# Adding the two halves of an attention context with an accumulating transfer of GpSimd

**Trace summary.** The page is one execution under the profiler, slowest core; times in us unless marked ns, Lnnn a source line. Parts: engine busy times, 40 slices in busy tenths (PEclk is TensorE's granted clock), DMA queues, the critical chain, the costliest instruction groups (busy, mean ns, idle before and its releaser), DMA issues.

```text
span 1082.1 us, 14864 instructions
## 1 busy us (share of the span) xinstructions
PE 947.5 (88%) x5037; PEld 741.0 (68%) x5037; DVE 738.8 (68%) x1315; ACT 401.3 (37%) x733; POOL 373.6 (35%) x425
## 2 busy tenths in 40 slices
PE   2979999999999999899789788887989889975993
PEld 1835565566888876588678677776878768774771
DVE  7466877876127557523578798988889866763687
ACT  2201011111122210412557576666667646224450
POOL 4420000000400042003105796869567465105562
PEclk9989999999999999899999999999999999956997
DMA  7210000000110001458800334130230221623450
GB/s 238 78 39 1 1 1 0 1 1 1 40 39 1 1 4 75 144 160 263 224 1 2 77 92 118 63 96 18 68 82 11 84 73 41 253 76 117 137 157 16
DMA packets 25507, 78.29 MB, mean 72 GB/s; under 512 B 5323, under 2 KB 5331, under 8 KB 23140
## 3 DMA queue, kind: packets, MB, share of 16 engines
q1 hardware_dynamic: 20164, 63.58, 18.9%
q0 software_dynamic: 4080, 11.48, 3.5%
q10 hardware_dynamic: 1200, 2.40, 1.0%
HBM read 54.31 MB, written 22.62 MB: 71 GB/s over the span
## 4 chain that ended last, share of the span: by engine, by line
PE 68%; DVE 18%; ACT 6%; issue 3%; POOL 3%; DMA 0%; DVEq 0%; SPq 0%; ACTq 0%; POOLq 0%
PE psum L824 12%; PE psum L894 10%; PE psum L835 8%; PE psum L953 6%; PE psum L910 4%; PE psum L999 3%; DVE pr_l L1811 3%; PE psum L1020 3%; DVE piece_neg L1742 3%; PE psum L1021 3%; PE psum L1000 2%; PE psum L1042 2%; PE psum L1167 2%; PE psum L1038 2%; ACT psum L1238 2%
## 5 line engine op out<-in xcount | busy, mean ns | idle before, releaser
L689 POOL CAST pr_h<-pr 128x626 fp32r<-128x626 f32 (+3 forms) x160 | 143.0, 899 | 145.9 <-ACT pr L1333 143.0
L1742 DVE TENSOR_REDUCE piece_neg<-psum 128x1 f32<-128x626 f32 (+3 forms) x160 | 127.7, 804 | 43.4 <-PE psum L1000 42.6
L1811 DVE TENSOR_TENSOR pr_l<-pr,pr_h 128x626 fp32r<-128x626 f32 (+3 forms) x160 | 148.2, 931 | 12.8 <-POOL pr_h L689 12.3
L1333 ACT ACTIVATE pr<-psum 128x626 f32<-128x626 f32 (+3 forms) x160 | 110.8, 693 | 104.2 <-PE psum L1021 103.5
L700 POOL CAST w_h<-stage 128x2048 fp32r<-128x2048 f32 x8 | 15.2, 1906 | 332.0 <-PE psum L824 228.2
L1577 DVE TENSOR_SCALAR hot_src<-iota,edge_t 125x1280 bf16<-125x1280 f16 x177 | 100.8, 570 | 36.3 <-PE psum L894 19.1
L1238 ACT ACTIVATE psum<-psum,piece_neg 128x626 f32<-128x626 f32 (+3 forms) x160 | 119.9, 749 | 7.4 <-DVE piece_neg L1742 6.6
L894 PE MATMUL psum<-hot_src,hot_dst 125*128 125x512 bf16 x531 | 111.8, 353 | 8.6 <-DVE hot_dst L1579 8.6
L894 PEld LDWEIGHTS psum<-hot_src,hot_dst 125*128 125x128 bf16 x531 | 40.2, 99 | 76.7 <-DVE hot_dst L1579 51.2
L1042 PE MATMUL psum<-pr_l,val 128*64 128x314 f32 (+3 forms) x320 | 74.9, 316 | 9.8 <-DVE pr_l L1811 9.6
L999 PE MATMUL psum<-big 128*128 128x314 f32 (+1 forms) x200 | 65.1, 335 | 18.3 <-ACT psum L1238 12.2
(11 more groups left out here) (354 smaller groups left out, 2261.4 us busy)
## 6 DMA issues: line engine op xcount, KB each, us to landing
stage<-in_w_all SPq DMA_DIRECT2D x10, 1024.0 KB, 4.8
qk_dram<-big SPq DMA_DIRECT2D x32, 320.0 KB, 4.4
experts<-in_w_experts SPq DMA_DIRECT2D x8, 1024.0 KB, 8.7
big<-qk_dram SPq DMA_DIRECT2D x20, 320.0 KB, 8.5
stack_x<-qk_dram SPq DMA_DIRECT2D x12, 320.0 KB, 7.7
big<-qk_dram SPq DMA_DIRECT2D x5, 640.0 KB, 5.1
acc<-in_x SPq DMA_DIRECT2D x9, 256.0 KB, 4.3
x_dram<-acc SPq DMA_DIRECT2D x9, 256.0 KB
```

Source lines behind the costliest of these rows:

```text
L689: pool.tensor_copy(pr_h[0:r, i % DEEP, 0:w], pr[0:r, i % DEEP, 0:w]).then_inc(s_phi, 1)
L1333: act.activation(pr[0:r, i % DEEP, 0:w], o_[0:r, at0:at1], ACT.Exp).then_inc(drained["S"], 1)
L1742: dve.tensor_reduce(piece_neg[0:rows(a), h % 2, a, c:c + 1], o_[0:rows(a), at0:at1], AX.X, ALU.max, negate=True) \
L1811: dve.tensor_tensor(pr_l[0:r, i % DEEP, 0:w], pr[0:r, i % DEEP, 0:w], pr_h[0:r, i % DEEP, 0:w].bitcast(F32), ALU.subtract).then_inc(s_plo, 1)
```

**Old kernel.**

| | before |
|---|---|
| median of 3 runs | 1086.6 us (1084.5 to 1087.27) |
| profiled execution, its time | 1084.16 us |
| profiled execution, its span | 1082.1 us |
| busy TensorE / VectorE / ScalarE / GpSimd | 947.5 / 738.8 / 401.3 / 373.6 us |
| value passes of attention (first and last start) | 577.5 to 924.4 us |

**Task.**

```python
q = (x @ Wq + bq).reshape(B, S, NH, dh)
k = (x @ Wk + bk).reshape(B, S, NH, dh)
v = (x @ Wv + bv).reshape(B, S, NH, dh)
scores = jnp.einsum('bqhd,bkhd->bhqk', q, k) / jnp.sqrt(jnp.float32(dh))
attn = jax.nn.softmax(scores, axis=-1)
ctx = jnp.einsum('bhqk,bkhd->bqhd', attn, v).reshape(B, S, D)
sa = ctx @ Wo + bo
```

**Modification.** The remainder pass of the values now uses the same 128 columns as the first pass. For odd heads the two parts of the values are stored in swapped order, so that the context of an odd head gathers its rounded part in the upper partitions. GpSimd issues a transfer that adds one half of the partitions of `sums` onto the other in place (`accum_op=ALU.add`), at step 14 for the first half of a head and at step 4 of the next head for the second; this replaces ScalarE's transfer and VectorE's addition. GpSimd rounds the sum at steps 17 and 7 (before: 16 and 6) and VectorE takes the remainder at steps 18 and 8 (before: 17 and 7), ahead of the shift in the former case. The last half of the last head is still added by VectorE.

```diff
+            def context_sum(i, half):
+                c, p0 = half % 2, half // 2 % 2 * DH
+                pool.wait_ge(s_phi, i + 1)
+                pool.wait_ge(s_avout, half + 1)
+                w = piece_cols(c)[2]
+                pool.dma_start(sums[p0:p0 + DH, c, 0:w], sums[DH - p0:P - p0, c, 0:w], accum_op=ALU.add).then_inc(s_low[c], 16)
...
             def context_hi(i, half):
...
-                pool.wait_ge(s_ctx, half + 1)
-                pool.tensor_copy(act_h[p0:p0 + DH, h // 2, q0:q1], context_f[p0:p0 + DH, h // 2, q0:q1]).then_inc(s_chi, 1)
+                pool.wait_ge(s_low[c], 16 * (h + 1))
+                pool.tensor_copy(act_h[p0:p0 + DH, h // 2, q0:q1], sums[p0:p0 + DH, c, 0:q1 - q0]).then_inc(s_chi, 1)
...
             for i in range(STEPS):
                 prob_hi(i)
                 h, j = divmod(i, 2 * T)
-                if j == 16:
+                if j == 14:
+                    context_sum(i, 2 * h)
+                if j == 4 and h:
+                    context_sum(i, 2 * h - 1)
+                if j == 17:
                     context_hi(i, 2 * h)
-                if j == 6 and h:
+                if j == 7 and h:
                     context_hi(i, 2 * h - 1)
                 if h + 1 < NH and 12 <= j <= 15:
                     row_sums(i, h + 1, j - 11)
...
+                own = val[0:r, t, h // 2, h % 2 * 2:h % 2 * 2 + 2, :]
                 for c0, c1 in parts:
-                    pe.matmul(turned[:, c0:c1], val[0:r, t, h, :], pr_h[0:r, i % DEEP, c0 - at0:c1 - at0], start=t == 0,
+                    pe.matmul(turned[:, c0:c1], own, pr_h[0:r, i % DEEP, c0 - at0:c1 - at0], start=t == 0,
...
                 for c0, c1 in parts:
-                    last = pe.matmul(turned[0:DH, c0:c1], val[0:r, t, h, 0:DH], pr_l[0:r, i % DEEP, c0 - at0:c1 - at0],
+                    last = pe.matmul(turned[:, c0:c1], own, pr_l[0:r, i % DEEP, c0 - at0:c1 - at0],
...
-            def context_low(half):
-                c, w = half % 2, piece_cols(half % 2)[2]
-                act.wait_ge(s_avout, half + 1)
-                act.dma_start(low[:, c, 0:w], sums[DH:P, c, 0:w]).then_inc(s_low[c], 16)
...
-            def context(half, k):
+            def context_lo(half):
                 h, c = divmod(half, 2)
...
-                if k == 0:
-                    dve.wait_ge(s_low[c], 16 * (h + 1))
-                    dve.tensor_tensor(a_f, sums[0:DH, c, 0:q1 - q0], low[:, c, 0:q1 - q0], ALU.add).then_inc(s_ctx, 1)
-                else:
-                    dve.wait_ge(s_chi, half + 1)
-                    dve.tensor_tensor(act_l[p0:p0 + DH, h // 2, q0:q1], a_f, act_h[p0:p0 + DH, h // 2, q0:q1].bitcast(F32),
-                                      ALU.subtract).then_inc(s_clo, 1)
+                dve.wait_ge(s_chi, half + 1)
+                dve.tensor_tensor(act_l[p0:p0 + DH, h // 2, q0:q1], sums[p0:p0 + DH, c, 0:q1 - q0],
+                                  act_h[p0:p0 + DH, h // 2, q0:q1].bitcast(F32), ALU.subtract).then_inc(s_clo, 1)
...
-                if j in (15, 17):
-                    context(2 * h, j - 15)
-                if j in (5, 7) and h:
-                    context(2 * h - 1, j - 5)
+                if j == 18:
+                    context_lo(2 * h)
+                if j == 8 and h:
+                    context_lo(2 * h - 1)
                 if j == 18 and h + 1 < NH:
                     shift(h + 1)
```

More of the change, by code:

```diff
@@ L124, in gps_layer @@
         assert o <= r_over + 40960
-        val = place("val", [P, T, NH, 2 * DH], F32R, r_p)
-        val_f = place("val_f", [P, T, NH, 2 * DH], F32, r_p)
+        val = place("val", [P, T, KC, 4, DH], F32R, r_p)
+        val_f = place("val_f", [P, T, KC, 4, DH], F32, r_p)
         stack_x = place("stack_x", [P, 4, NP], F32R, r_acc)
@@ L133, in gps_layer @@
         sums = place("sums", [P, 2, 626], F32, r_p + 40960)
-        low = place("low", [DH, 2, 626], F32, r_p + 46080)
+        low = place("low", [P, 626], F32, r_p + 46080)
         neg_shift = place("neg_shift", [P, P], F32, r_w + 22688)
@@ L1092, in _ @@
                 project(sa_bank[t], t, [KC - 1]).then_inc(s_sa, 1)
-            pe.wait_ge(s_ctx, 2 * NH)
+            pe.wait_ge(s_ctx, 1)
             for t in (6, 7):
@@ L1219, in context_out @@
                 if half >= 2:
-                    act.wait_ge(s_ctx, half - 1)
+                    act.wait_ge(s_clo, half - 1)
                 if half < 2 * NH - 1:
@@ L1223, in context_out @@
                 else:
-                    act.activation(low[:, 1, 0:w], turned[DH:P, at0:at1], ACT.Copy).then_inc(s_avout, 1)
-            def context_low(half):
-                c, w = half % 2, piece_cols(half % 2)[2]
-                act.wait_ge(s_avout, half + 1)
-                act.dma_start(low[:, c, 0:w], sums[DH:P, c, 0:w]).then_inc(s_low[c], 16)
+                    act.activation(low[DH:P, 0:w], turned[0:DH, at0:at1], ACT.Copy).then_inc(s_avout, 1)
             def row_exps(h, a, c):
@@ L1318, in _ @@
                     wait_filled(act, ("o", T - 1))
-                act.activation(val[0:r, t, :, 0:DH], val_f[0:r, t, :, DH:2 * DH], ACT.Copy) \
+                act.activation(val[0:r, t, :, 0:4:3, :], val_f[0:r, t, :, 1:3, :], ACT.Copy) \
                    .then_inc(s_vh, 1)
@@ L1333, in _ @@
                 act.activation(pr[0:r, i % DEEP, 0:w], o_[0:r, at0:at1], ACT.Exp).then_inc(drained["S"], 1)
-                if i >= 13 and j in (3, 13):
-                    context_low((i - 13) // T)
                 if 12 <= j <= 15 and h + 1 < NH:
@@ L1355, in _ @@
             h_, (q0, _q, q1) = NH - 1, HALVES[1]
-            act.wait_ge(s_ctx, 2 * NH)
+            act.wait_ge(s_ctx, 1)
             act.activation(act_h[DH:P, h_ // 2, q0:q1], context_f[DH:P, h_ // 2, q0:q1], ACT.Copy).then_inc(s_chi, 1)
@@ L1722, in value_lo @@
                 dve.wait_ge(s_vh, t + 1)
-                dve.tensor_tensor(val[0:rows(t), t, :, DH:2 * DH], val_f[0:rows(t), t, :, DH:2 * DH],
-                                  val[0:rows(t), t, :, 0:DH].bitcast(F32), ALU.subtract) \
+                dve.tensor_tensor(val[0:rows(t), t, :, 1:3, :], val_f[0:rows(t), t, :, 1:3, :],
+                                  val[0:rows(t), t, :, 0:4:3, :].bitcast(F32), ALU.subtract) \
                    .then_inc(s_vl, 1)
@@ L1795, in _ @@
                 o_ = wait_filled(dve, ("v", t))
-                dve.tensor_tensor(val_f[0:r, t, :, DH:2 * DH], o_[0:r, 0:D].rearrange("p (h d) -> p h d", h=NH),
-                                  row_c[0:r, 0, :].rearrange("p (h d) -> p h d", h=NH), ALU.add) \
+                dve.tensor_tensor(val_f[0:r, t, :, 1:3, :], o_[0:r, 0:D].rearrange("p (k a d) -> p k a d", k=KC, a=2),
+                                  row_c[0:r, 0, :].rearrange("p (k a d) -> p k a d", k=KC, a=2), ALU.add) \
                    .then_inc(drained[jobs[("v", t)][0]], 1)
@@ L1812, in prob_lo @@
                                   ALU.subtract).then_inc(s_plo, 1)
-            def context(half, k):
+            def context_lo(half):
                 h, c = divmod(half, 2)
                 p0, (q0, _q, q1) = h % 2 * DH, HALVES[c]
-                a_f = context_f[p0:p0 + DH, h // 2, q0:q1]
-                if k == 0:
-                    dve.wait_ge(s_low[c], 16 * (h + 1))
-                    dve.tensor_tensor(a_f, sums[0:DH, c, 0:q1 - q0], low[:, c, 0:q1 - q0], ALU.add).then_inc(s_ctx, 1)
-                else:
-                    dve.wait_ge(s_chi, half + 1)
-                    dve.tensor_tensor(act_l[p0:p0 + DH, h // 2, q0:q1], a_f, act_h[p0:p0 + DH, h // 2, q0:q1].bitcast(F32),
-                                      ALU.subtract).then_inc(s_clo, 1)
+                dve.wait_ge(s_chi, half + 1)
+                dve.tensor_tensor(act_l[p0:p0 + DH, h // 2, q0:q1], sums[p0:p0 + DH, c, 0:q1 - q0],
+                                  act_h[p0:p0 + DH, h // 2, q0:q1].bitcast(F32), ALU.subtract).then_inc(s_clo, 1)
             for i in range(STEPS):
@@ L1845, in _ @@
             dve.wait_ge(s_avout, 2 * NH)
-            dve.wait_ge(s_ctx, 2 * NH - 1)
             at0, at1, w = piece_cols(1)
-            dve.tensor_tensor(a_f, turned[0:DH, at0:at1], low[:, 1, 0:w], ALU.add).then_inc(s_ctx, 1)
+            dve.tensor_tensor(a_f, turned[DH:P, at0:at1], low[DH:P, 0:w], ALU.add).then_inc(s_ctx, 1)
             dve.wait_ge(s_chi, 2 * NH)
```

**Forecast.** No single engine was taken to bound attention; its chain runs through VectorE, GpSimd and ScalarE. Terms -5 + 7 + 5.6 gave about +8 us, taken as +4.4 for later slack: 1091 us, between 1081 and 1100.

**Effect.** Change in run time: +1.0%.

The changed kernel takes 1097.81 us (median of 4 runs, 1093.85 to 1102.06) where the kernel before, on the same chip, takes 1086.93 us: a ratio of 1.0105 with a 95% interval of 1.0064 to 1.0146. It is slower. The profiled execution took 1093.85 us with a span of 1092.1 us (before 1082.1 us).

The account below looks back on a forecast made before the run.

Parts of the forecast that it names:

- Removing the odd half's addition: VectorE in attention: this 0.71 us addition lies on the chain; removing it over about 7 heads gains 5 us.
- The issue on GpSimd: Step 14 of each head, ahead of the log-sum step ScalarE waits for: costs 7 x 1.0 = 7 us.
- The transfer lands: GpSimd's transfers land in 3.7 us, 5.9 at most; three steps give about 6.5 us, so in time.
- The subtraction ahead of the shift: VectorE, even half, moved from step 17 to 18: lengthens the chain by 7 x 0.8 = 5.6 us.
- unchanged by the wider pass: Second value pass in attention: it streams the same columns, so TensorE was expected to be unchanged.
- the 8 us: Attention: sum of -5 for the removed addition, +7 for GpSimd's issue and +5.6 for the subtraction, about +8 us.
- later slack: Later idle time was to absorb some of the about +8 us, so +4.4 us was taken.
- The prediction's way to a faster kernel: Issue brief, shift's delay hidden, both halves' additions count, 15 x 0.71 = 10.7 us less: 1076 us; chance of faster 0.22.

**Why the prediction had the direction right and the size too small.**

The prediction said slightly slower, 1091 us (+4.4) within 1081 to 1100; measured are 1097.8 us against 1086.9, near the upper end of that range. Its mechanism held. The main cause of the slowdown is order on in-order engines at the end of each head: GpSimd issues its transfer ahead of the log-sum steps for which ScalarE waits, and VectorE takes a remainder directly ahead of the shift for which TensorE waits. As written the changed kernel is 1.05% slower than the kernel before. With only the subtraction moved behind the shift it takes 1091.4 us, 0.52% slower. With the issue and the rounding moved behind the log-sum steps too (and the last head left alone) it takes 1082.9 us, 0.26% faster. By the ratios, the loss of 11.4 us is some 5.8 us for the place of the subtraction and some 8.5 us for the place of the issue and what hangs on it, less 2.8 us of gain. By the intervals the first of these is uncertain by some 5 us and the second by some 3; but no run as written (1093.9 to 1102.1 us) was as fast as the slowest with the subtraction moved (1092.3 us).

The terms, one by one:

- Removing the odd half's addition was to save 5 us (the odd half is the second half of a head's queries). With both orders put right, all that is left of the change is worth 2.8 us (ratio 0.9974). The direction was right and the size too large. One reason is in the rows: the subtraction, moved by one step, now runs beside GpSimd's roundings and takes 1.20 us or more at six of seven odd halves, where it had taken 0.81 us at four of them; over the seven that is 1.9 us more. It was not tried by itself, and what the issue at the odd halves costs was not either. The Trainium skill, page "SBUF — State Buffer", section "Who interferes with whom", has it that a VectorE instruction with two SBUF inputs contends with a GpSimd instruction that reads SBUF; the trace agrees: 1.20 us for 0.81 beside casts of 2.92 us for two.
- The issue on GpSimd was to cost 7 x 1.0 = 7 us. In the changed kernel, moving the issue together with the rounding and the remainder gave 8.5 us. Its chain shows why the term was somewhat small there: a head's issue is 0.87 us with 0.28 us ahead of it. In the kernel before, an extra plain issue at the same step, held for 0.61 us, cost only 3.4 us (1.0031). The transfer lands in 2.9 us, early enough, as said.
- The subtraction ahead of the shift was to cost 5.6 us. In the changed kernel it cost 5.8 us. Alone, in the kernel before, it cost 4.4 us (1.0041).
- TensorE was to be unchanged by the wider pass. True: the wider pass alone gave 0.9995 (0.9976 to 1.0014), though each load grew from 134 to 188 ns.
- Some of the 8 us were to be absorbed by later slack, which left 4.4. This is the step that failed. No row showed that slack, and in the changed kernel the two costs came to some 14 us, not below the 12.6 that had been added up for them. In the kernel before, a plain issue and the late subtraction together cost 6.1 us (1.0056, interval 1.0034 to 1.0079), so there a part was covered; that did not carry over.

The prediction's way to a faster kernel, 1076 us, stayed closed as long as the two orders stood; without them 1082.9 us was reached.

What stays open is why the two orders cost some 14 us in the changed kernel and some 6 us in the kernel before. About 7 x 0.26 = 1.8 us of that is an estimate for the longer hold of an accumulating issue (0.87 us for 0.61). For the rest the intervals are wide (1.0064 to 1.0146 for the changed kernel, from four runs), and TensorE's clock goes with it: the changed kernel's fastest run, with a mean granted clock of 0.950, took 1093.85 us; its other three, with 0.938 to 0.942, took 1097.5 to 1102.1 us. The kernel before ran between 0.942 and 0.952. In the traces, the part of the clock that was not granted in attention adds up to 8.5 us before, 12.0 us in the changed kernel's fastest run, and 8.5 us again with both orders put right. The prediction had no term for that. But it is 13.7 us in the kernel before with a plain issue and the late subtraction, so in these traces the clock does not set the two kernels apart. Whether it makes up the rest in the slower runs was not isolated, nor how much of it is cause and how much comes with the longer gaps.

**What to carry to other kernels.**

When work leaves a busy engine, look at what the receiving engine has to do next and for whom. One instruction put ahead of the one that another engine waits for can cost its length once per round: here the subtraction of 0.81 us cost 0.8 us a head in the changed kernel, and 0.6 us in the kernel before. Put new side work (an issue, a remainder that nobody needs soon) directly behind the instruction on the chain, and move it together with all that depends on it, except at the last round, where its result is needed at once; here that turned a change of +1% into one of -0.26%. And don't take off a share for "later slack" unless a row shows that slack.

**What the runs showed that was not expected.**

- An accumulating transfer of 64 partitions x 2.5 KB, issued by GpSimd, holds it for 0.87 us and lands after 2.9 us; a plain one of the same shape holds it for 0.61 us and lands after 2.4 us (medians).
- Runs of one kernel mostly differ with TensorE's mean granted clock. With the subtraction moved alone in the kernel before, runs of 0.940 took 1093.4 us and more, runs of 0.948 1086.6 and 1088.0 us. The four runs of the changed kernel with the subtraction behind the shift don't show it: 0.954 took 1091.0 us and 0.947 took 1089.1 us.
- At one head's end, a gap lengthened by some 0.7 us (1.96 us for 1.25) was followed by a stretch at a granted clock of 0.57 where the kernel before had 1.00, so a delay there can cost more than its length.
- Widening a weight load from 64 to 128 columns (134 to 188 ns) cost nothing measurable in 320 loads that overlap matmuls.
